# The end of the last chunks: blocks reordered, last gelu row transposed on TensorE, last output by halves

**Profiler page.** One profiled execution on the slowest core, in us unless ns is written; L12 is line 12 of the kernel. 1 busy time (PEld: TensorE's weight loads), 2 busy tenths in 40 slices (PEclk: granted clock), 3 DMA queues, 4 the chain that ended last, 5 costly groups with the idle time before them and its releaser, 6 DMA issues.

```text
span 1661.1 us, 30781 instructions; the slowest of 8 cores (1649.5 to 1661.1 us)
## 1 busy us (share of the span) xinstructions
PE 1488.8 (90%) x9510; PEld 799.3 (48%) x9510; DVE 1272.0 (77%) x2089; ACT 1279.0 (77%) x2066; POOL 231.4 (14%) x283
## 2 busy tenths in 40 slices
PE   2689898989988998467999999999999999999995
PEld 1456565656655665332444444444444444444442
DVE  3578787877888887476778787878787878787754
ACT  3678878888988887448788787878787878787871
POOL 1122222222222222100010101010101010101000
PEclk9889999999999999778999999999999999999998
DMA  8878898888999989864343434343333343434323
GB/s 269 268 241 278 280 306 282 280 281 264 280 306 296 273 270 278 265 238 134 57 90 83 89 83 89 83 89 83 90 83 93 80 87 86 93 80 86 76 64 77
DMA packets 238066, 283.75 MB, mean 171 GB/s; under 512 B 178224, under 2 KB 187072, under 8 KB 232400
## 3 DMA queue, kind: packets, MB, share of 16 engines
q1 hardware_dynamic: 231104, 243.97, 52.5%
q0 software_dynamic: 6800, 37.80, 7.6%
HBM read 197.35 MB, written 42.51 MB: 144 GB/s over the span
## 4 chain that ended last, share of the span: by engine, by line
PE 55%; DVE 15%; ACT 10%; DMA 9%; issue 7%; POOL 1%; DVEq 1%; SPq 1%; ACTq 0%; POOLq 0%
PE F2b L890 13%; PE F1a L806 13%; PE F2a L890 13%; PE F1b L806 12%; ACT s_E L1421 4%; DMA s_E<-lts 2%; DMA qw2s<-s_wqo 2%; DVE s_ksm L965 2%; DMA lts<-s_ltp 1%; DVE s_Ab L1016 1%; ACT s_wst L1376 1%; DVE s_ssq L963 1%; DVE s_wqo L1067 1%; PE KO L765 1%; PE KO L670 1%
## 5 line engine op out<-in xcount | busy, mean ns | idle before, releaser
L890 PE MATMUL F2a<-s_w2r,s_qhfm 128*128 128x512 fp8e4 x1024 | 235.0, 384 | 7.6 <-DMA s_qhfm<-s_uh 7.6
L806 PE MATMUL F1b<-s_w1r,s_qxfm 128*128 128x512 fp8e4 x1024 | 233.9, 382 | 4.7 <-ACT F1b L1459 4.7
L890 PE MATMUL F2b<-s_w2r,s_qhfm 128*128 128x512 fp8e4 x1024 | 232.7, 381 | 4.8 <-DMA s_qhfm<-s_uh 4.8
L806 PE MATMUL F1a<-s_w1r,s_qxfm 128*128 128x512 fp8e4 x1024 | 231.5, 379 | 1.9 <-DMA s_qxfm<-s_xu 1.9
L1421 ACT ACTIVATE s_E<-s_E,s_ebias 128x128 f32<-128x128 f32 x512 | 154.6, 390 | 12.9 <-POOL s_E L575 12.9
L890 PEld LDWEIGHTS F2a<-s_w2r,s_qhfm 128*128 128x128 bf16 x1024 | 100.9, 99 | 132.0 <-issue 13.7
L1598 ACT ACTIVATE s_uh<-s_gel,s_mmagic 128x1024 bf16<-128x1024 f16 x128 | 145.3, 1137 | 22.6 <-DVE s_gel L1147 22.6
L806 PEld LDWEIGHTS F1b<-s_w1r,s_qxfm 128*128 128x128 bf16 x1024 | 100.6, 98 | 127.9 <-issue 8.9
L890 PEld LDWEIGHTS F2b<-s_w2r,s_qhfm 128*128 128x128 bf16 x1024 | 100.7, 98 | 127.0 <-issue 7.6
L806 PEld LDWEIGHTS F1a<-s_w1r,s_qxfm 128*128 128x128 bf16 x1024 | 100.0, 98 | 122.9 <-issue 2.4
L1583 ACT ACTIVATE s_gel<-F1a,s_c1col 128x1024 f16<-128x1024 f32 x64 | 71.3, 1113 | 100.3 <-PE F1a L806 100.1
(11 more groups left out here) (175 smaller groups left out, 2674.8 us busy)
## 6 DMA issues: line engine op xcount, KB each, us to landing
s_E<-lts POOLq DMA_DIRECT2D x32, 1024.0 KB, 11.5
s_wst<-w1T SPq DMA_DIRECT2D x64, 512.0 KB, 9.2
s_wst<-w2T SPq DMA_DIRECT2D x64, 512.0 KB, 8.4
s_xin<-x SPq DMA_DIRECT2D x32, 512.0 KB, 10.1
s_Pb<-pts SPq DMA_DIRECT2D x64, 256.0 KB, 9.9
s_xres<-x SPq DMA_DIRECT2D x32, 512.0 KB, 10.9
x2s<-s_xres SPq DMA_DIRECT2D x32, 512.0 KB, 9.6
s_xq<-x2s SPq DMA_DIRECT2D x32, 512.0 KB, 4.2
```

The lines of the kernel that those rows point to most:

```text
L806: i = e.matmul(out, qxfm[c % 2][:, kc * 128:(kc + 1) * 128], w1r[:, lo:lo + 512], start=False, stop=(kc == 7), skip_group_check=True)
L890: i = e.matmul(F2[d % 2][:, eh * 512:(eh + 1) * 512], qhfm[:, kc * 128:(kc + 1) * 128], w2r[:, kc * D + eh * 512:kc * D + (eh + 1) * 512], ...
```

**Starting point.**

| | before |
|---|---|
| time, median of 3 | 1664.18 us (1662.67 to 1785.88) |
| span of the profiled execution, slowest core | 1661.1 us |
| spans of the eight cores | 1649.5 to 1661.1 us |
| busy: PE, VectorE, ScalarE | 90%, 77%, 77% |
| matmuls of `ffn1` and `ffn2` in the chain that ended last | 51% of the span |
| TensorE's granted clock, 1560 to 1620 us | 1.00 |
| the same, 1620 to 1640 us | 0.83 |

**Reference program.**

```python
def bitlinear(x, w, b):
    dqx = act_quant_fake(x)          # per row: 127 / max|x|, rounded
    dqw = weight_quant_fake(w)       # -1, 0, 1 times a scale
    return einsum('btd,hd->bth', dqx, dqw) + b
h = layernorm(x, ln1_w, ln1_b)
h = bitlinear(h, w1, b1)             # 1024 -> 4096
h = gelu(h, approximate=False)
h = layernorm(h, ln2_w, ln2_b)       # over 4096
out = bitlinear(h, w2, b2)           # 4096 -> 1024
...
x = x + _layernorm(_L0_ffn_ref(_layernorm(x), ...))
```

**Patch.** Two of the `ffn2` blocks move from between the last `ffn1` blocks to behind them (`lag_f`), and one `unbias_h` likewise (`lag_u`). VectorE's last two chunks take both halves of the quantising together, with the output of two chunks earlier behind them. The last chunk's quantised row is transposed by TensorE against an identity (`turn_last`) and read from PSUM by ScalarE, with `ffn2` of block 123 between the pairs of transposes. Its `ffn2` computes one half of the output columns over all 32 slices of the hidden row, then the other; moments, normalisation (one half on ScalarE, one on VectorE), residual and store go by halves. `c2col` has four columns instead of two, and three semaphores are new.

```diff
--- before.py
+++ after.py
...
@@ -333,6 +336,13 @@
 
     LAG_U = 6
     LAG_F = 7
+    LAST = NTT - 1
+
+    def lag_u(n):
+        return LAG_U + (n >= 4 * NTT - 7)
+
+    def lag_f(n):
+        return LAG_F + (n >= 4 * NTT - 7) + (n >= 4 * NTT - 3)
 
     def carried(c):
         return c - c // n_chunks
@@ -524,12 +534,14 @@
             load_xq(4)
             q.wait_ge(x2_ready, NTT)
             q.dma_start(x2_d[c * CH:(c + 1) * CH, :], xres[c % 2][:]).then_inc(x2_st[c % 2], 16)
-        for n in range(4 * NTT + LAG_U):
+        turned = 0
+        for n in range(4 * NTT + 3):
             c, j = n // 4, n % 4
-            if j == 0 and 4 <= c <= NTT:
+            if j == 0 and 4 <= c < NTT:
                 store_y(c - 4)
-            if n >= LAG_U:
-                turn_h(n - LAG_U)
+            if n - lag_u(n) == turned:
+                turn_h(turned)
+                turned += 1
             if j == 1 and c + 1 < NTT:
                 turn_x(c + 1)
             if j == 1 and 2 <= c and c + 3 < NTT:
@@ -538,10 +550,14 @@
                 if c + 3 >= NTT - 2:
                     q.wait_ge(x2_st[(c + 3) % 2], 16 * (NTT // 2))
                 load_xq(c + 3)
-        for c in range(NTT - 3, NTT):
+        for c in range(NTT - 4, LAST):
             store_y(c)
+        for half in (1, 0):
+            q.wait_ge(y_ready, NTT + 1 - half)
+            q.dma_start(yd[LAST * CH:NTT * CH, half * 512:(half + 1) * 512],
+                        xq[:, (LAST % XB) * D:(LAST % XB + 1) * D][:, half * 512:(half + 1) * 512]).then_inc(y_st[LAST % XB], 16)
         for i in range(XB):
-            q.wait_ge(y_st[i], 16 * len(range(i, NTT, XB)))
+            q.wait_ge(y_st[i], 16 * (len(range(i, NTT, XB)) + (i == LAST % XB)))
 
     def gpsimd_program():
         q = nc.gpsimd
@@ -631,14 +647,17 @@
         for c in range(NTT + 2):
             if c + 3 < NTT:
                 pow_first(c + 3)
-            if c >= 2:
+            if 2 <= c < NTT - 2:
                 q.wait_ge(v3_ready, c - 1)
                 q.tensor_tensor(sm3[:, 1:2], sm3[:, 0:1], mhalf[:], ALU.pow).then_inc(r3_ready, 1)
             if 0 <= c < NTT:
                 q.wait_ge(v2_ready, c + 1)
                 q.tensor_tensor(sm2[:, 3:4], sm2[:, 2:3], mhalf[:], ALU.pow).then_inc(r2_ready, 1)
+            if c >= NTT - 2:
+                q.wait_ge(v3_ready, c - 1)
+                q.tensor_tensor(sm3[:, 1:2], sm3[:, 0:1], mhalf[:], ALU.pow).then_inc(r3_ready, 1)
         for i in range(XB):
-            q.wait_ge(y_st[i], 16 * len(range(i, NTT, XB)))
+            q.wait_ge(y_st[i], 16 * (len(range(i, NTT, XB)) + (i == LAST % XB)))
 
     def tensor_program():
         e = nc.tensor
@@ -893,11 +912,43 @@
                                  start=(kc == 0), stop=(kc == 31))
             i.then_inc(f2_blk, 1)
 
-        for n in range(4 * NTT + LAG_F):
+        def turn_last(b):
+            e.wait_ge(qh_ready, 2 * LAST + 1 + b // 2)
+            e.wait_ge(gel_done, 4 * NTT - 1 + b % 2)
+            if b >= 2:
+                e.wait_ge(ht_out, b - 1)
+            for k8 in range(8):
+                lo = b * 1024 + k8 * 128
+                i = e.matmul(F1[b % 2][:, k8 * 128:(k8 + 1) * 128], gel[LAST % 2][:, lo:lo + 128],
+                             identb[:], start=True, stop=True)
+            i.then_inc(tr_full, 1)
+
+        def ffn2_last(eh):
+            if eh == 0:
+                e.wait_ge(f2_free, LAST - 1)
+            for kc in range(32):
+                if eh == 0 and kc % 8 == 0:
+                    e.wait_ge(ht_out, kc // 8 + 1)
+                i = e.matmul(F2[LAST % 2][:, eh * 512:(eh + 1) * 512],
+                             qhfm[:, kc * 128:(kc + 1) * 128],
+                             w2r[:, kc * D + eh * 512:kc * D + (eh + 1) * 512],
+                             start=(kc == 0), stop=(kc == 31))
+            i.then_inc(f2_half, 1)
+
+        fed = 0
+        for n in range(4 * NTT + LAG_F + 2):
             if 1 <= n < 4 * NTT:
                 ffn1(n // 4, n % 4)
-            if n >= LAG_F:
-                ffn2((n - LAG_F) // 4, (n - LAG_F) % 4)
+            if n - lag_f(n) == fed and fed < 4 * LAST:
+                if fed == 4 * LAST - 1:
+                    turn_last(0)
+                    turn_last(1)
+                ffn2(fed // 4, fed % 4)
+                fed += 1
+        turn_last(2)
+        turn_last(3)
+        ffn2_last(0)
+        ffn2_last(1)
 
     def vector_program():
         e = nc.vector
@@ -1140,7 +1191,7 @@
             step(e.tensor_tensor(g[:], g[:], ln2b[:], ALU.add))
             L.settle()
             step(e.tensor_reduce(sm2[:, 6:7], g[:], AX.X, ALU.max, apply_absolute_value=True))
-            scale_of(sm2[:, 6:8], c2col[:, c % 2:c % 2 + 1], 1)
+            scale_of(sm2[:, 6:8], c2col[:, c % 4:c % 4 + 1], 1)
 
         def quant_hidden(c, half):
             g = gel[c % 2][:, half * 2048:(half + 1) * 2048]
@@ -1150,7 +1201,7 @@
             fo = fout[c % 2]
             e.wait_ge(f2_blk, 4 * (c + 1))
             L.settle()
-            L.done(e.scalar_tensor_tensor(fo[:], F2[c % 2][:], c2col[:, c % 2:c % 2 + 1], b2x[:],
+            L.done(e.scalar_tensor_tensor(fo[:], F2[c % 2][:], c2col[:, c % 4:c % 4 + 1], b2x[:],
                                           ALU.mult, ALU.add), f2_free)
             moments(fo, bns, mv3)
             if c:
@@ -1166,6 +1217,36 @@
             xs = xq[:, (c % XB) * D:(c % XB + 1) * D]
             e.wait_ge(ny_done, c + 1)
             L.done(e.tensor_tensor(xs, xs, fout[c % 2][:], ALU.add), y_ready)
+
+        def end_a():
+            fo = fout[LAST % 2]
+            for half in range(2):
+                cols = slice(half * 512, (half + 1) * 512)
+                e.wait_ge(f2_half, half + 1)
+                L.settle()
+                step(e.scalar_tensor_tensor(fo[:, cols], F2[LAST % 2][:, cols],
+                                            c2col[:, LAST % 4:LAST % 4 + 1], b2x[:, cols],
+                                            ALU.mult, ALU.add))
+                L.settle()
+                step(e.bn_stats(bns[:, half * 6:(half + 1) * 6], fo[:, cols]))
+            L.settle()
+            step(e.bn_aggr(mv3[:], bns[:]))
+            L.settle()
+            e.wait_ge(ny_done, LAST)
+            L.done(e.tensor_scalar(sm3[:, 0:1], mv3[:, 1:2], 1e-5, None, ALU.add), v3_ready)
+
+        def end_b():
+            fo = fout[LAST % 2]
+            xs = xq[:, (LAST % XB) * D:(LAST % XB + 1) * D]
+            norm_out_m(LAST)
+            L.settle()
+            step(e.tensor_scalar(fo[:, 512:1024], fo[:, 512:1024], sm3[:, 1:2], sm3[:, 2:3],
+                                 ALU.mult, ALU.add))
+            L.settle()
+            L.done(e.tensor_tensor(xs[:, 512:1024], xs[:, 512:1024], fo[:, 512:1024], ALU.add),
+                   y_ready)
+            e.wait_ge(ny_done, NTT)
+            L.done(e.tensor_tensor(xs[:, 0:512], xs[:, 0:512], fo[:, 0:512], ALU.add), y_ready)
 
         step(e.memset(ones[:], 1.0))
         step(e.memset(mhalf[:], -0.5))
@@ -1305,28 +1386,40 @@
         e.wait_ge(rows2_in, 2 * 16)
         norm_in_a(2)
         norm_in_m(2)
-        for c in range(NTT + 3):
-            if 1 <= c <= NTT:
+        for c in range(NTT - 2):
+            if 1 <= c:
                 quant_hidden(c - 1, 1)
-            if c + 2 < NTT:
-                norm_in_b(c + 2)
-                quant_in(c + 2)
+            norm_in_b(c + 2)
+            quant_in(c + 2)
             if c + 3 < NTT:
                 norm_in_a(c + 3)
             if c == 2:
                 e.wait_ge(bias_in, 16)
-            if 2 <= c < NTT + 2:
+            if 2 <= c:
                 norm_out_a(c - 2)
                 norm_out_m(c - 2)
-            if c < NTT:
-                hidden_stats(c)
+            hidden_stats(c)
             if c + 3 < NTT:
                 norm_in_m(c + 3)
             if c >= 3:
                 add_out(c - 3)
-            if c < NTT:
-                norm_hidden(c)
-                quant_hidden(c, 0)
+            norm_hidden(c)
+            quant_hidden(c, 0)
+        quant_hidden(NTT - 3, 1)
+        for c in range(NTT - 2, NTT):
+            hidden_stats(c)
+            add_out(c - 3)
+            norm_hidden(c)
+            quant_hidden(c, 0)
+            quant_hidden(c, 1)
+            norm_out_a(c - 2)
+            norm_out_m(c - 2)
+        norm_out_a(LAST - 1)
+        norm_out_m(LAST - 1)
+        add_out(LAST - 2)
+        add_out(LAST - 1)
+        end_a()
+        end_b()
 
     def scalar_program():
         e = nc.scalar
@@ -1599,28 +1692,47 @@
                                 AF.Identity, bias=mmagic[:]), uh_done)
 
         seed(1)
-        for n in range(4 * NTT + LAG_U):
+        def unload_last(b):
+            e.wait_ge(tr_full, b + 1)
+            e.wait_ge(f2_blk, 4 * (LAST - 1) + b + 1)
+            L.done(e.activation(qhfm[:, b * 1024:(b + 1) * 1024], F1[b % 2][:], AF.Identity,
+                                bias=mmagic[:]), ht_out)
+
```

(49 more changed lines are left out.)

**Forecast.** TensorE was taken to bind in the steady part, a serial path at the end. About 2.5 us from earlier last matmuls and 2.3 from halving, together about 5 us (0.3%), gave 1658.5 us, range 1651.5 to 1663.5.

**After the run.** Run time stayed within half a per cent, down by 0.47%.

| | before | after |
|---|---|---|
| time, median of 23 runs each | 1665.56 us | 1658.56 us |
| after / before | | 0.9953, 95% interval 0.9936 to 0.9971 |
| span of the profiled execution, slowest core | 1661.1 us | 1657.5 us |
| spans of the eight cores | 1649.5 to 1661.1 us | 1641.1 to 1657.5 us |
| busy: PE, VectorE, ScalarE | 90%, 77%, 77% | 90%, 77%, 77% |

The change makes the kernel 0.47% faster, 7.8 us (4.8 to 10.7 us) of 1665.56. The medians take in all 23 runs; the ratio compares fast runs alone (in slow ones the cores of one die show a lower granted clock), so it is not quite the quotient of the medians. Cores reach the end of the program at different times: before the change, chunk 29's statistics start between 1548.34 and 1559.84 us on the eight cores, ahead of anything that the change moves.

The account below looks back on a forecast made before the run.

Parts of the forecast that it names:

- block 127 of the first FFN ends 6.9 us earlier: Program's end on TensorE: moving two second-FFN blocks behind the last first-FFN block may end it near 1605.5 us.
- only some 4.3 us of that reach the statistics: Last gelu row: ScalarE's norm_y(28) waits to about 1606 us, so of 6.9 us some 4.3 reach the statistics.
- 1.7 had been put down: Chunk 30's statistics: predicted to start near 1585.8 us instead of 1587.46, from perhaps half a block gained.
- TensorE runs dry and starts slowly: TensorE ahead of the last row's transposes: dry at about 1622.7 us, then a slow start, 1.85 us over.
- the last matmuls end 2.5 us earlier: Last 64 matmuls on TensorE: predicted to end near 1648.5 us, 2.5 us gained.
- two pairs of transposes had been put at 1.5 us each: TensorE's transposes of the last quantised row: about 1.5 us a pair, estimated, around a held-back block of 3.45 us.
- halving shortens the 10.1 us behind the last matmul by 2.3: Behind the last matmul: halving evict, moments, normalisation and store should take about 2.3 of 10.1 us.
- without the hold of that normalisation there is no gap and the gain is near 11 us: Alternative case: should norm_y(28) not hold the last gelu, TensorE has no gap and the gain is near 11 us.
- the strongest way to end slower: Program's end: blocked ScalarE and half-clock transposes push the last 64 matmuls past 1655, giving 1667 us; chance of slower 0.01.
- The sum had 5 us: Whole change: 2.5 us ahead of the last matmul's end and about 2.3 behind it, together about 5 us, 0.3%.

**Why the prediction came out right, and which terms were off.**

The main cause: two second-FFN blocks were moved behind the last first-FFN block, so that the last gelu row, from whose statistics a serial path runs to the program's end, was there earlier. Times are counted from VectorE's statistics of chunk 29's gelu row, which the change does not touch. With the old order of the blocks alone put back (VectorE's new order, the transposition and the halves kept) the kernel took 0.9998 of the time before (0.9978 to 1.0018), and the stretch from chunk 29's statistics to the end was 100.45 us, against 94.33 with the change and 101.26 before it. Of the 6.9 us that this stretch gained, 5.1 lie ahead of the last statistics. The one moved unload of ScalarE and the two moved blocks were put back together, so their shares are not parted, and no run has them with VectorE's old order. The predicted time was 1658.5 us; measured were 1658.56 us and a ratio of 0.9953 (0.9936 to 0.9971).

- Forecast: block 127 of the first FFN ends 6.9 us earlier. Measured: it ended 45.66 us behind chunk 29's statistics instead of 52.56, 6.90 us.
- Forecast: only some 4.3 us of that reach the statistics, because ScalarE's normalisation of chunk 28's output waits for VectorE and holds the last gelu. Measured: the mechanism held. ScalarE waited 3.07 us there, the gelu started 2.0 us behind its block, and with that normalisation put behind the gelu the statistics came another 1.84 us earlier. The size was off: 5.1 us reached them, because chunk 30's statistics gained 2.43 us (27.62 to 25.19), where 1.7 had been put down.
- Forecast: TensorE runs dry and starts slowly, and the last matmuls end 2.5 us earlier. Measured: the dry time came, 2.64 us, and the slow start with it; the gain of 2.5 us is the term that was mis-sized most. The last matmuls end 86.45 us behind chunk 29's statistics (1649.29 less 1562.84) instead of 91.12 (1650.96 less 1559.84), 4.7 us earlier. 0.8 us of the difference came in with the statistics. The rest is the way from the first quantised half to the last matmul, put at 22.5 us and measured at 21.1: two pairs of transposes had been put at 1.5 us each, an estimate for which no row was given, with the slow start of 1.85 us on top. A pair at full clock takes 0.90 us, and the slow pair, 1.73 us, already holds part of the slow start. On two of the eight cores TensorE did not start slowly, and there this way took 19.5 us.
- Forecast: halving shortens the 10.1 us behind the last matmul by 2.3. Measured: it was 1.9 (8.2 us). Without the halves the stretch was 2.2 us longer.
- Forecast: without the hold of that normalisation there is no gap and the gain is near 11 us. Measured: with it moved, the ratio was 0.9931 (0.9904 to 0.9957) and the stretch 10.2 us shorter than before. The gap did not go: 0.94 us stayed, but behind it the held-back block took 3.62 us on all eight cores, as at full clock.
- Forecast: the strongest way to end slower: the blocked ScalarE and half-clock transposes push the last matmuls past 1655 us, which gives 1667. Measured: ScalarE was blocked and the first transposes ran slowly, but the last matmuls came earlier. The price was also summed a little too high: 1655 is 4.0 us behind the 1650.96 of before, and less the 2.3 us of the halving that makes 1665.9 of 1664.18.

The sum had 5 us; the stretch gained 6.9 and the times 7.8 (4.8 to 10.7). That the time was met almost to the tenth is luck: the gain was low by 2 to 3 us, the 1658.5 us put down lie 0.7 below what the sum gives (1664.18 less 5), and the median of before was 1664.18 us in the three runs that the prediction went by, 1665.56 in the 23 of the comparison.

What the transposition on TensorE brings is small: with the DMA back in its place the stretch was 95.09 us, 0.8 longer. It saves 1.16 us of unload and 3.19 us of DMA, and pays with the held-back block, second-FFN block 123, which stands between the two pairs of transposes and takes 4.44 us. The Trainium skill, "TensorE: Matmul & The Clock Gate", Part 4 (PE-mode transpose), says of TensorE's transpose mode, a matmul of the data against an identity, that its output goes to PSUM, so that a copy has to follow. The trace agrees for this kernel's plain matmuls against an identity: ScalarE's copies out of PSUM take 1.11 us each here, about as long as the unload that they replace.

The gains do not add up: 6.1, 2.2 and 0.8 us for order, halves and transposition, each put back alone, against 6.9 in all. The way from the first quantised half to the last matmul shows where the 2.2 us go (medians of the eight cores): 20.7 us before, 21.0 after, 22.1 with the old order of the blocks, 21.6 with the DMA. Without the new order TensorE was dry for 7.32 us ahead of the transposes instead of 2.64, and this way was then 1.3 us longer than it had been with the DMA; so 1.1 us of the order's 6.1 only undo what the transposition with its slow start costs there. And the transposition's gain is counted from 21.6, a way that the new order had made longer, and not from the 20.7 of before, against which it shortens nothing. No run has the transposition alone. Whether it gains more with the held-back block ahead of its first pair was not tried.

**What to carry to other kernels.**

At a program's end, count back from the last serial path and run first whatever starts it; blocks that nothing waits for fill the time behind it. Then look in every engine's program order at what stands ahead of the operation that was brought forward: here one operation moved out of the way on ScalarE brought the statistics forward by 1.8 us, and shortened the stretch to the end by 3.25, as TensorE's slow start fell away too. Lay traces of programs whose cores arrive at different times side by side at an event that the change does not touch.

**What the runs showed of the hardware.**

A short dry time of TensorE did not cost the same on each core. After the change it was dry for 2.64 to 2.70 us on all eight cores in one execution, and the held-back block behind it took 3.62 us on two cores and 4.17 to 4.81 us on six. Behind 0.94 us, with chunk 28's normalisation moved, it took 3.62 us on all eight. Before the change TensorE was dry for 2.38 to 2.60 us ahead of 32 matmuls, and these took 8.75 us on seven cores and 7.07 on one. The granted clock in stretches of 5 us of the slowest core after the change (window, length, busy time and instructions of PE, PEld, DVE, ACT and POOL, granted clock, DMA share, GB/s):

```profile
1620.00:1625.00 5.00, 5.00 (x25) 2.29 (x24) 4.89 (x2) 0.00 (x0) 0.00 (x0) 1.00 0.12 48
1625.00:1630.00 5.00, 2.36 (x21) 1.77 (x20) 4.57 (x7) 0.58 (x1) 0.00 (x0) 0.86 0.00 0
1630.00:1635.00 5.00, 5.00 (x29) 2.35 (x27) 2.26 (x7) 1.65 (x2) 0.55 (x1) 0.80 0.02 5
1635.00:1640.00 5.00, 5.00 (x31) 2.44 (x29) 3.22 (x7) 3.53 (x4) 0.55 (x1) 1.00 0.00 0
```

and with the lags put back, behind 7.32 us:

```profile
1635.00:1640.00 5.00, 1.91 (x17) 1.84 (x18) 4.47 (x8) 0.75 (x1) 0.00 (x0) 0.50 0.00 0
1640.00:1645.00 5.00, 5.00 (x17) 1.88 (x16) 1.80 (x5) 1.48 (x2) 0.55 (x1) 0.67 0.01 2
```

1.00 is the upper of the two levels, 2.4 GHz, and 0.50 the lower, 1.2 GHz; 0.67, 0.80 and 0.86 are stretches that hold both. Eight transposes took 0.45 us at the upper level and, from 1639.10 us on with the lags put back, 0.85 us at the lower one. And VectorE's and ScalarE's operations on half the columns took more than half the time: 0.75 us against 1.28 for the evict, 0.82 against 1.24 for the normalisation.
